# Where TensorE computes the tile of the row maxima within an attention step

## The diff under test

In every step the two matmuls of the tile of the maxima are issued between the two groups A and B (four value matmuls) and the group C (two value matmuls), where before they were issued behind the four matmuls of the scores. The other groups keep their order; the programs of the other engines are the same.

```diff
 LATE = 3
-ORDER = ["SSMABC"] * STEPS
+ORDER = ["SSABMC"] * STEPS
```

## What the kernel has to compute

```python
qkv = x @ Wqkv                                   # 1024 positions, 12 heads of 64
rel_h = jnp.einsum('bhwc,hkc->bhwk', r_q, Rh)
rel_w = jnp.einsum('bhwc,wkc->bhwk', r_q, Rw)
bias = (rel_h[..., :, None] + rel_w[..., None, :]).reshape(B * hn, S, S)
scores = scale * jnp.einsum('bqc,bkc->bqk', q, k) + bias
attn = jax.nn.softmax(scores, axis=-1)
out = jnp.einsum('bqk,bkc->bqc', attn, v)
...
return x + (out @ Wproj + bproj)
```

## Baseline

| | before |
|---|---|
| median of 3 (us) | 4118.99 (4117.29 to 4125.28) |
| profiled execution (us) | 4103.59 |
| span of its profile (us) | 4101.5 |
| TensorE matmul busy | 3981.9 us, 97% |
| VectorE busy | 2755.1 us, 67% |
| ScalarE busy | 2081.5 us, 51% |
| GpSimd busy | 366.7 us, 9% |
| mean granted TensorE clock | 0.993 |

### Profiler output for the unedited kernel

One profiled execution on the slowest core, in us unless ns is written; L12 is line 12 of the kernel. 1 busy time (PEld: TensorE's weight loads), 2 busy tenths in 40 slices (PEclk: granted clock), 3 DMA queues, 4 the chain that ended last, 5 costly groups with the idle time before them and its releaser, 6 DMA issues.

```text
span 4101.5 us, 59558 instructions
## 1 busy us (share of the span) xinstructions
PE 3981.9 (97%) x19312; PEld 3065.1 (75%) x19312; DVE 2755.1 (67%) x2813; ACT 2081.5 (51%) x2248; POOL 366.7 (9%) x119
## 2 busy tenths in 40 slices
PE   7999999999999999999999999999999999999998
PEld 5976689666896668866688666886678866788666
DVE  4388753887538874388644886448865488645885
ACT  2267622776227753277532775327753377523774
POOL 2100021000210011100111001110011100111001
PEclk9999999999999999999999999999999999999999
DMA  7567556675566655767457674576755676566665
GB/s 265 215 204 209 178 212 227 205 203 170 211 241 205 194 165 211 261 195 207 142 217 262 190 207 143 217 261 191 212 167 210 244 208 188 188 228 232 193 197 182
DMA packets 299588, 846.60 MB, mean 206 GB/s; under 512 B 67128, under 2 KB 143288, under 8 KB 278304
## 3 DMA queue, kind: packets, MB, share of 16 engines
q1 hardware_dynamic: 280880, 841.25, 62.7%
q10 hardware_dynamic: 18432, 1.60, 0.3%
HBM read 626.43 MB, written 235.14 MB: 210 GB/s over the span
## 4 chain that ended last, share of the span: by engine, by line
PE 69%; issue 9%; DVE 8%; ACT 7%; DMA 4%; SPq 2%; ACTq 2%; DVEq 0%; POOL 0%; POOLq 0%
PE ps L521 12%; PE ps L523 12%; PE ps L522 12%; PE ps L550 5%; PE ps L569 5%; ACT R L782 5%; PE ps L571 5%; PE ps L590 5%; PE ps L585 4%; PE ps L584 4%; PE ps L663 4%; DVE R L944 3%; DMA R<-r_scratch 3%; ACTq L790 2%; DVE nmax L924 1%
## 5 line engine op out<-in xcount | busy, mean ns | idle before, releaser
L944 DVE TENSOR_TENSOR R<-p,R 128x1024 fp32r<-128x1024 f32 x768 | 951.5, 1240 | 245.9 <-ACT R L782 221.3
L779 ACT ACTIVATE p<-ps 128x1024 f32<-128x1024 f32 x768 | 789.8, 1028 | 546.6 <-PE ps L571 399.3
L521 PE MATMUL ps<-R 128*128 128x512 f32 (+1 forms) x2880 | 1012.1, 351 | 17.8 <-POOL R L1148 6.6
L924 DVE TENSOR_REDUCE nmax<-ps 128x1 f32<-128x1024 f32 x768 | 937.2, 1220 | 136.9 <-PE ps L550 131.1
L523 PE MATMUL ps<-R 128*128 128x512 f32 (+1 forms) x2880 | 1005.2, 349 | 0.0
L522 PE MATMUL ps<-R 128*128 128x512 f32 (+1 forms) x2880 | 1004.7, 349 | 0.0
L782 ACT ACTIVATE R<-ps 128x1024 fp32r<-128x1024 f32 x768 | 786.6, 1024 | 0.0
L1148 POOL TENSOR_TENSOR R<-wraw,R 128x1536 fp32r<-128x1536 f32 x97 | 359.7, 3709 | 3569.1 <-ACT R L770 3569.1
L521 PEld LDWEIGHTS ps<-R 128*128 128x128 f32 x2880 | 548.3, 190 | 95.9 <-DVE R L1022 9.2
L584 PE MATMUL ps<-R,V 128*65 128x512 f32 x1536 | 603.7, 393 | 10.8 <-ACT attn L770 8.5
L585 PE MATMUL ps<-R,V 128*64 128x512 f32 x1536 | 604.0, 393 | 0.0
(11 more groups left out here) (57 smaller groups left out, 2195.1 us busy)
## 6 DMA issues: line engine op xcount, KB each, us to landing
R<-q_scratch SPq DMA_DIRECT2D x96, 1024.0 KB, 6.8
R<-r_scratch SPq DMA_DIRECT2D x576, 128.0 KB, 5.4
wraw<-in_wqkv SPq DMA_DIRECT2D x75, 768.0 KB, 6.9
q_scratch<-R SPq DMA_DIRECT2D x48, 1024.0 KB, 4.6
k_scratch<-R SPq DMA_DIRECT2D x48, 1024.0 KB, 4.9
r_scratch<-R SPq DMA_DIRECT2D x48, 1024.0 KB, 5.5
R<-k_scratch SPq DMA_DIRECT2D x192, 256.0 KB, 4.0
R<-k_scratch SPq DMA_DIRECT2D x96, 512.0 KB, 5.7
```

Of the source, the lines that this page charges most:

```text
L521: pe.matmul(out, a[0], b[0], start=first, stop=False)
L779: act.activation(p32[:, u % 2, :], D(u % 2), ACT.Exp, scale=SCALE).then_inc(probs_ready, 1)
L924: dve.tensor_reduce(nmax[:, e, j:j + 1], D(1) if spare and j % 2 else D(2), AX_X, ALU.max, negate=True).then_inc(max_taken, 1)
L944: dve.tensor_tensor(Pl[u % PROBS], p32[:, u % 2, :], Ph[u % PROBS], ALU.subtract).then_inc(lo_ready, 1)
```

## Expected

The prediction took TensorE as the limit in the steps of a head. From 4118.99 us it took off 12 us saved at the reduction and added 13 us lost at the copies: about 4120 us, range 4101 to 4136 us.

## Measured

The kernel now needs 0.77% more time.

The changed kernel takes 4150.74 us (median of 6, 4139.12 to 4156.16) against 4118.14 us before (median of 6). The ratio is 1.0077, with a 95% interval of 1.0058 to 1.0096: 32.6 us more. The profiled execution before took 4103.59 us, less than any of these six, and the one after 4150.91 us, about its median. So the two traces (spans 4101.5 and 4149.0 us) differ by 47.5 us, which is more than the medians do.

What follows compares the result with a forecast made beforehand.

Steps and rivals of the forecast that it cites:

- its first: In a head's steps TensorE is the limit; the head phase loses only 28.2 us, in 40 waits for VectorE's reduction.
- The saving at the reduction: At PE's waits for VectorE's reduction: a gain of about 12 us, 8 from 32 steps, some 4 from eight other waits.
- the 32 waits of step 14: Waits for the reduction, 0.79 us in the one read, each shrinking only by about 0.25 us: 8 us over 32.
- The cost at the copies: At a head's first step, value weights would load slightly before the bank copies finish: 0.15 us at 88 steps, 13 us.

## Afterwards

### Why the prediction was wrong

The prediction was about 4120 us, no change, with a range up to 4136 us. Measured were 4150.74 us, ratio 1.0077. In what follows steps are counted over a pair of heads, 0 to 7 for the even head and 8 to 15 for the odd one.

**The main cause, which the sum had no term for, is a chain through VectorE, SyncE and the DMA engines.** With the tile of the maxima 0.9 us later in step 2, VectorE takes its maxima later, and all that it does behind them slides, down to the reciprocal of the previous pair's sums, which comes 0.83 us later. SyncE works its list in order: it stores the reciprocals, loads them back, loads a set of operands for the next pair's even head, and only then issues the bias rows (the part of the relative position bias among the operands) that the scores of step 10 need. These often landed just too late already before: PE waited 14.1 us for them in the whole run, and 45.0 us with the change. On average over the 32 pairs in the middle of the images they were issued 0.80 us later and landed 1.14 us later. In these pairs step 9, which holds the wait, grew by 0.97 us and step 10 by 0.43 us, of 1.38 us lost per pair. Moves of the reciprocal alone show it. Put ahead of step 3's reduction in the changed kernel, it brought the time from 4150.7 to 4111.6 us and the wait to 9.6 us. Put one reduction later in the kernel before, it cost 54.5 us (4173.8 us, with a wait of 65.8 us). With the tile late in all steps but 2 and 3, and early in these, the wait was 17.1 us and the kernel was no slower than before (ratio 0.9983). The loads of the next maxima's operands, which also go out 0.8 us later, are not the cause: with the reciprocal early they stayed as late, and the loss was gone. The step of the prediction that failed is its first: it took the 28.2 us of waits for the reduction for all that TensorE loses in the steps of the heads, and gave the wait for bias rows no term, though the same list of waits had it with 14.1 us. It let the next exponential, subtraction, normalisation and reduction slide, and never asked what else stands behind the reduction in VectorE's own order.

The Trainium skill says in "DMA: Bandwidth & Descriptors", section "Anatomy of one DMA — SWDGE (gpsimd) path", that "DMA engines do not wait on semaphores": a wait is served by the sequencer that issues the transfer. By that rule all that stands behind a waiting issue waits with it, and the trace agrees: the load of the next set went out 16.11 us behind step 0 before and 16.92 us after, as late as the reciprocals' store had become.

**The saving at the reduction was judged rightly in its mechanism, and was smaller.** The prediction said that the reduction's own start moves back with its deadline, that the row's cast comes about 0.7 us later and ScalarE's next exponential with it, so that only about 12 of 28.2 us of waits go. Measured were 0.86 us for the cast and 8 us of waits (28.2 to 20.2 us). But that figure is partly luck, since PE comes to the reduction later behind a long wait for bias rows: with the reciprocal alone moved later these waits fell to 20.4 us with no tile moved. Between the two kernels with an early reciprocal they fell from 30.7 to 22.5 us, and at the 32 waits of step 14, from which the prediction expected 8 us, from 25.9 to 22.5 us, 3.4 us. With the tile late in all steps but 2 and 3, the row was cast only 0.37 us later than before and these waits vanished, with 4100.1 us against 4110.5 us for the kernel before beside it: it was the row's chain that held the reduction.

**The cost at the copies was over-sized.** The prediction took 0.15 us at each of 88 first steps, 13 us, from the times of the weight loads. The step behind the even head's copies did grow, by 0.11 us, but the one behind the odd head's copies did not (2.77 and 2.78 us), though the reading was made at such a one: there the first value matmul starts 0.92 us behind its step, and the copy is done at 0.79 us; only its weight load had to wait. That makes about 4 us. With the late tile in the first step alone the kernel was 0.26% slower, but by its trace the larger part of that was a new wait one step on, where an early tile followed the late one.

**A second price that the sum left out is TensorE's clock behind a long wait.** Windows of the changed kernel around its longest wait for bias rows (stretch, length, busy times of the engines, then granted clock, DMA share and GB/s):

```profile
2932.00:2939.00 7.00, 7.00 (x32) 4.64 (x31) 5.96 (x6) 6.03 (x8) 0.00 (x0) 1.00 0.98 255
2939.00:2942.40 3.40, 0.63 (x4) 0.16 (x2) 2.36 (x2) 0.75 (x1) 0.00 (x0) 0.98 1.00 295
2942.40:2943.60 1.20, 1.20 (x3) 1.01 (x4) 0.00 (x0) 0.00 (x0) 0.00 (x0) 0.50 0.56 186
2943.60:2946.00 2.40, 2.40 (x7) 1.45 (x7) 0.00 (x0) 1.51 (x2) 0.00 (x0) 0.57 0.10 31
2946.00:2949.00 3.00, 3.00 (x14) 2.08 (x14) 2.48 (x3) 1.56 (x3) 0.00 (x0) 1.00 0.30 79
```

PE stood idle for 2.77 us, and the granted clock was 0.50 and 0.57 over the next 3.6 us, 1.2 GHz for most of it: the rows count ten matmuls there, and 14 in the 3.0 us behind it at full clock. This is what makes step 10 longer. Of the 32 steps 10 in the middle pairs nine took 4.04 to 4.45 us, each behind a wait of 1.8 to 2.8 us for bias rows, and the others 2.9 us or less; in the trace of the kernel before, none was above 3 us. Nine times about 1.5 us are the 0.43 us per pair. Five more of the nine, in windows of 2.6 to 4.4 us from their start, show granted clocks of 0.55 to 0.69. So 31 us of waits and some 14 us of half clock make up nearly all of the 47.5 us between the traces. The Trainium skill, "TensorE: Matmul & The Clock Gate", section "What's actually happening", has two clock states, half when TensorE has been idle and full when it is busy. On these two the trace agrees, with 0.50 behind the idle stretch and 1.00 ahead of it and further on.

**A third price is the later row in the last pair of each image.** The tiles of the maxima end there with step 2, so that steps 3 to 5 last 2.3 us each, and the row for the odd head has less time. The odd head's first scores began 0.5 to 1.7 us later behind the pair's start than before. The first eight steps grew by 1.05 us, 8 us over eight images; the first pair of each image, where the waits for the reduction in its step 1 went, gave 3 us back. With the reciprocal early in both kernels the last pair still costs 0.74 us. This term is read from the traces, and no run has it alone; with the tile late in all steps but 2 and 3, step 5 of that pair, which holds the wait, takes 2.58 us, against 3.14 us in the changed kernel and 2.29 us before.

What stays open is the size of each part by the timings: the reciprocal's place is worth 0.92% in the changed kernel (1.0077 to 0.9985) but already 0.63% in the kernel before (1 to 0.9937). By the timings alone the chain thus adds 0.29% through the change, 12 us, and 0.48% (0.9937 to 0.9985), 16 to 20 us, stay even with an early reciprocal, of which the traces place 6 us in the last pairs; each of these ratios has an interval of 0.2% to either side. By the traces the chain, with the clock behind its waits, is nearly all of it. The profiled execution before was 15 us under its median. Over 25 further executions of the kernel before, the time falls as the mean granted clock rises: 4139.8 us was at 0.987, 4105.6 us at 0.994 and the median, 4119.3 us, at 0.991, and the profiled one had 0.993. So it may have had fewer long waits with half clock behind them than most; no trace of a slower execution shows it. What is measured is that with either cure, an early reciprocal or an early tile in steps 2 and 3, no loss against the kernel before is left.

### What to carry to other kernels

When a producer is moved later on one engine, list everything that its consumer does behind it in program order, not only what reads its result: a reciprocal of 0.25 us that had nothing to do with the moved tile carried the delay. Follow each such item through the queue that waits for it, and look for a wait, however small, at the far end: here 14.1 us in 16 waits, in the list before the change, said that this chain had no slack. And read a boundary in each of its kinds, here behind the even and behind the odd head, before multiplying one reading by all of them.

### What the runs showed of the hardware

At the end of the chain the DMA engines are nearly always busy: in the windows above their share was 0.98 and 1.00, at 255 and 295 GB/s, in the 10 us ahead of the late landing. The bias rows took 7.38 and 7.73 us from issue to landing in the two chains shown, where the fastest transfer of the same line took 2.5 us. An issue can be long too. SyncE's timeline in the changed kernel, within the loads of the next set:

```profile
1348.86 0.64 SPq L318 DMA_DIRECT2D R<-r_scratch  x1
1349.69 1.48 SPq L310 DMA_DIRECT2D R<-r_scratch  x1
```

One issue of L310 takes 1.48 us here, and 0.60 us at the median of its 384.

The half clock was not expected for so short a wait. The nine slow steps stand behind waits of 1.8 to 2.8 us; three other waits of 1.9 to 2.1 us in the same trace led to none, so the length of the wait alone does not decide. In the trace of the kernel before, with no slow step, the longest wait for bias rows was 1.6 us. So a wait that grew to two microseconds could cost more than its own growth, here about 1.5 us on top in nine of 32 pairs.
